# Recurrent two-score attention on one core: the linear states stored with 64 columns in place of 256

### What is the reference?

```python
xn = _layernorm(x, axis=-1)
q1, k1, q2, k2, v = (xn @ W.T, split into 16 heads of 8; q and k rotated)
s1 = jnp.einsum('bqhd,bkhd->bhqk', q1, k1)
s2 = jnp.einsum('bqhd,bkhd->bhqk', q2, k2)
pattern = jnp.where(causal[None, None], s1 / D * (s2 / D), 0.0)
y = jnp.einsum('bhqk,bkhd->bqhd', pattern, v).reshape(B, T, C)
s = y @ Wout.T
g = _silu(_L0_ffn_ref(xn, L0_ffn_Wg, L0_ffn_We))    # 8 experts, the best 2 weighted
x = x + s * g
```

### Which lines change?

The state of a group of 32 partitions is kept as 64 columns, each partition holding the 64 numbers of its own head. The `k2` columns are copied into four mostly zero blocks of 32 (`k2h`, one head's 8 columns in each), and the increments of the four heads of a group are accumulated into the same 64 columns by four matmuls. The from-state product takes the head-masked `q2Th`, one matmul of 64 columns for each head, in place of one of 256 columns with `q2T`; `q2T` goes away. The scores of a call are now issued ahead of all its from-state products.

```diff
-        q2T = four("q2T", [P, P])
-        q2Th = two("q2Th", [P, GH, P])
+        q2Th = four("q2Th", [P, GH, P])
+        k2h = four("k2h", [P, NG, GH, GH * D])
-        dS = four("dS", [P, NSUB, GH * ZF])
-        S_lo = [sb(f"S_lo{c}", [P, GH * ZF]) for c in range(NCH)]
-        S_mid = [sb(f"S_mid{c}", [P, GH * ZF]) for c in range(NCH)]
+        dS = four("dS", [P, NSUB, ZF])
+        S_lo = [sb(f"S_lo{c}", [P, ZF]) for c in range(NCH)]
+        S_mid = [sb(f"S_mid{c}", [P, ZF]) for c in range(NCH)]
...
 def increments(at, c):
+                pe.wait_ge(k2h_ready, at(1))
-                for u in range(NSUB if c < NCH - 1 else 1):
-                    rows = slice(u * SUB, (u + 1) * SUB)
-                    for gr in range(NG):
-                        mm = pe.matmul(p_ds[32 * gr:32 * gr + 32, u, :],
-                                       rot[b][rows, 3 * C + 32 * gr:3 * C + 32 * gr + 32],
-                                       kv[b][rows, gr * GH * ZF:(gr + 1) * GH * ZF],
-                                       start=True, stop=True, skip_group_check=True)
+                for h in range(GH):
+                    for u in range(NSUB if c < NCH - 1 else 1):
+                        rows = slice(u * SUB, (u + 1) * SUB)
+                        for gr in range(NG):
+                            mm = pe.matmul(p_ds[32 * gr:32 * gr + 32, u, :], k2h[b][rows, gr, h, :],
+                                           kv[b][rows, (gr * GH + h) * ZF:(gr * GH + h + 1) * ZF],
+                                           start=(h == 0), stop=(h == GH - 1), skip_group_check=True)
...
 def from_state(...):
-                mm = pe.matmul(p_z[half][to, gi * GH * ZF:(gi + 1) * GH * ZF], q2T[c % 4][rows, cols], S[rows, :],
-                               start=(gi == 1), stop=True, skip_group_check=True)
+                mm = pe.matmul(p_z[half][to, (gi * GH + h) * ZF:(gi * GH + h + 1) * ZF], q2Th[c % 4][rows, h, cols],
+                               S[rows, :], start=(gi == 1 and h == 0), stop=True, skip_group_check=True)
...
 def scores_and_states(at, c, gi):
-                for u in range(NSUB):
-                    for half in range(2):
-                        if exists(at):
+                if exists(at):
+                    for u in range(NSUB):
+                        for half in range(2):
                             score(at, c, gi, half, u)
-                        if exists(old):
-                            from_state(old, co, 1 - gi, half, u)
+                if exists(old):
+                    for h in range(GH):
+                        for u in range(NSUB):
+                            for half in range(2):
+                                from_state(old, co, 1 - gi, half, u, h)
...
 def mask_state(at, c):
-                for r in range(GH):
-                    cols = slice(r * ZF, (r + 1) * ZF)
-                    cp = nc.scalar.activation(dS[c][:, 0:us, cols], p_ds[:, 0:us, cols], ACT.Copy,
-                                              scale=cst[:, C_HEAD + r:C_HEAD + r + 1])
+                cp = nc.scalar.copy(dS[c][:, 0:us, :], p_ds[:, 0:us, :])
...
+            def spread_k2(at, c):
+                act.wait_ge(rot_ready[1], at(1))
+                if is_peeled(at, 0, 1):
+                    act.wait_ge(k2h_zero, 4)
+                heads = k2h[c % 4][:, :, :, :].rearrange("p g h (r j) -> p g (h r) j", r=GH)[:, :, 0:GH * GH:GH + 1, :]
+                nc.scalar.copy(heads, rot[c % 4][:, 3 * C:4 * C].rearrange("p (g h j) -> p g h j", g=NG, h=GH)).then_inc(k2h_ready, 1)
...
 def front(at, c):
-                nc.scalar.copy(q2T[c % 4][:, :], p_tt[:, P:2 * P]).then_inc(q2T_ready, 1)
...
 def step(at, c):   # ScalarE
                 run(front, at, c, 0)
+                run(spread_k2, at, c, 0)
...
 # GpSimd, once at the start
+            for b in range(4):
+                nc.gpsimd.memset(k2h[b][:, :, :, :], 0.0).then_inc(k2h_zero, 1)
```

More of the change, by code:

```diff
@@ L140, in attention_moe_kernel @@
         p_qk = bank[0]
-        p_ds = bank01[:, :, 0:GH * ZF]
+        p_ds = bank01[:, :, 0:ZF]
         p_vl = p_y = p_out = bank[1]
@@ L157, in attention_moe_kernel @@
         y_mm, out_mm = sem("y_mm"), sem("out_mm")
-        q2T_ready = sem("q2T_ready")
+        k2h_zero, k2h_ready = sem("k2h_zero"), sem("k2h_ready")
         mask_ok, w_bits_ok = sem("mask_ok"), sem("w_bits_ok")
@@ L267, in transpose_x @@
                 if not is_peeled(at, 0, 2):
-                    pe.wait_ge(q2T_ready, at(-1))
+                    pe.wait_ge(q2Th_ready, at(-1))
                 pe.transpose(p_tt[:, 2 * P:3 * P], xn[c % 2][:, :], ident).then_inc(x_mm, 1)
@@ L390, in score, with from_state @@
                 mm = pe.matmul(p_s2[half][cols, gi * GH * SUB:(gi + 1) * GH * SUB], k2T[p][rows, cols],
-                               q2Th[p][rows, :, cols], start=True, stop=True, skip_group_check=True)
+                               q2Th[c % 4][rows, :, cols], start=True, stop=True, skip_group_check=True)
                 if u == NSUB - 1:
                     mm.then_inc((s2_first if gi == 0 else s2_mm)[half], 1)
-            def from_state(at, c, gi, half, u):
+            def from_state(at, c, gi, half, u, h):
                 if c == 0 and u == 0:
@@ L403, in from_state @@
                 to = slice((u ^ half) * SUB, ((u ^ half) + 1) * SUB)
-                mm = pe.matmul(p_z[half][to, gi * GH * ZF:(gi + 1) * GH * ZF], q2T[c % 4][rows, cols], S[rows, :],
-                               start=(gi == 1), stop=True, skip_group_check=True)
-                if u == NSUB - 1 and gi == 1:
+                mm = pe.matmul(p_z[half][to, (gi * GH + h) * ZF:(gi * GH + h + 1) * ZF], q2Th[c % 4][rows, h, cols],
+                               S[rows, :], start=(gi == 1 and h == 0), stop=True, skip_group_check=True)
+                if u == NSUB - 1 and gi == 1 and h == GH - 1:
                     mm.then_inc(z_first[half], 1)
@@ L423, in scores_and_states @@
                     if gi == 0:
-                        pe.wait_ge(q2T_ready, old(1))
+                        pe.wait_ge(q2Th_ready, old(1))
                         if co == 0:
@@ L594, in front @@
                 for r in range(GH):
-                    head = nc.scalar.activation(q2Th[c % 2][:, r, :], p_tt[:, P:2 * P], ACT.Copy,
+                    head = nc.scalar.activation(q2Th[c % 4][:, r, :], p_tt[:, P:2 * P], ACT.Copy,
                                                 scale=cst[:, C_HEAD + r:C_HEAD + r + 1])
                 head.then_inc(q2Th_ready, 1)
-                nc.scalar.copy(q2T[c % 4][:, :], p_tt[:, P:2 * P]).then_inc(q2T_ready, 1)
             def copy_y(at, c):
```

### What does the profiler show before the change?

The page is one execution under the profiler, slowest core; times in us unless marked ns, Lnnn a source line. Parts: engine busy times, 40 slices in busy tenths (PEclk is TensorE's granted clock), DMA queues, the critical chain, the costliest instruction groups (busy, mean ns, idle before and its releaser), DMA issues.

```text
span 257.2 us, 11735 instructions
## 1 busy us (share of the span) xinstructions
PE 244.2 (95%) x4290; PEld 166.7 (65%) x4290; DVE 231.0 (90%) x736; ACT 214.5 (83%) x900; POOL 218.7 (85%) x373
## 2 busy tenths in 40 slices
PE   6959999999999999999999999999999999999882
PEld 2325567766766777666767777766766777766551
DVE  0797999999999999999999999999999999998572
ACT  2477988899989998899989998898989998997831
POOL 2698999789988999889988999889988999887421
PEclk9998999999999999999999999999999999999997
DMA  5910000000000000000000000000000000000000
GB/s 135 320 41 5 0 4 3 13 15 6 13 13 10 15 14 13 13 10 11 13 10 13 14 15 13 13 14 4 15 13 10 15 14 13 13 14 13 14 23 20
DMA packets 11111, 6.03 MB, mean 23 GB/s; under 512 B 944, under 2 KB 11056, under 8 KB 11056
## 3 DMA queue, kind: packets, MB, share of 16 engines
q1 hardware_dynamic: 10624, 5.09, 6.9%
q10 hardware_dynamic: 432, 0.20, 0.3%
HBM read 3.19 MB, written 2.10 MB: 21 GB/s over the span
## 4 chain that ended last, share of the span: by engine, by line
PE 85%; issue 5%; SPq 3%; DMA 2%; ACT 1%; DVE 1%; POOL 0%; POOLq 0%; DVEq 0%; ACTq 0%
PE bank L390 13%; PE bank L454 13%; PE bank L471 10%; PE bank L293 10%; PE bank L295 7%; PE bank L294 7%; PE bank L379 7%; PE bank L288 4%; PE bank L315 3%; PE bank L270 3%; PE bank L481 2%; PE bank L328 2%; DMA x_sb<-in_L_attn_x 2%; SPq L237 2%; PE bank L364 1%
## 5 line engine op out<-in xcount | busy, mean ns | idle before, releaser
L558 ACT ACTIVATE wF<-bank,exp_chosen 128x128 f32<-128x128 f32 x256 | 81.7, 497 | 19.6 <-PE bank L295 15.7
L662 POOL TENSOR_TENSOR kv<-rot,vl 128x1024 f32<-128x1024 f32 x32 | 62.5, 1954 | 0.1
L888 DVE TENSOR_TENSOR qZ<-bank,rot 128x512 f32<-128x512 f32 x64 | 41.2, 686 | 4.7 <-PE bank L454 4.0
L767 DVE TENSOR_TENSOR trig<-bank,cst 128x512 f32<-128x512 f32 (+2 forms) x96 | 42.3, 495 | 3.0 <-PE bank L288 3.0
L390 PE MATMUL bank<-q2Th,k2T 32*64 32x256 f32 x512 | 43.5, 399 | 1.2 <-ACT q2Th L595 0.9
L868 DVE TENSOR_TENSOR s2m<-bank,cst 128x512 f32<-128x512 f32 x64 | 42.9, 671 | 0.0
L454 PEld LDWEIGHTS bank<-kv,s2m 64*64 64x64 f32 x2048 | 33.3, 134 | 14.1 <-issue 14.0
L293 PE MATMUL bank<-w_hi,xnT_hi 128*128 128x512 f32 (+1 forms) x84 | 39.9, 475 | 0.3 <-issue 0.3
L844 DVE TENSOR_REDUCE f<-wF 128x128 f32<-128x1024 f32 x32 | 38.6, 1207 | 0.1
L454 PE MATMUL bank<-kv,s2m 64*64 64x64 f32 x2048 | 38.0, 221 | 0.6 <-issue 0.6
L595 ACT ACTIVATE q2Th<-bank,cst 128x128 f32<-128x128 f32 x128 | 36.8, 385 | 0.0
(11 more groups left out here) (79 smaller groups left out, 550.3 us busy)
## 6 DMA issues: line engine op xcount, KB each, us to landing
out<-res SPq DMA_DIRECT2D x32, 64.0 KB, 1.5
x_sb<-in_L_attn_x SPq DMA_DIRECT2D x7, 256.0 KB, 4.5
w_e<-in_L_ffn_We SPq DMA_DIRECT2D x1, 512.0 KB, 4.0
x_sb<-in_L_attn_x SPq DMA_DIRECT2D x1, 192.0 KB, 2.4
cst<-shape_consts SPq DMA_DIRECT2D x1, 166.5 KB, 3.1
w_raw<-in_L_attn_Wk ACTq DMA_DIRECT2D x1, 64.0 KB, 2.2
x_sb<-in_L_attn_x SPq DMA_DIRECT2D x1, 64.0 KB, 2.0
w_raw<-in_L_attn_Wv ACTq DMA_DIRECT2D x1, 64.0 KB, 2.6
```

Of the source, the lines that this page charges most:

```text
L558: mul = nc.scalar.activation(wF[c % 2][:, :, e], p_f[:, (e - half * EB) * C:(e - half * EB + 1) * C], ACT.Copy, scale=exp_chosen[c % 2][:, ...
L662: nc.gpsimd.tensor_tensor(kv[c % 4][:, :].rearrange("p (h d i) -> p h d i", h=H, d=D), k1.unsqueeze(2).to_broadcast([P, H, D, D]), v.unsqu ...
L767: return nc.vector.tensor_tensor(trig[:, :, cols].rearrange("p s (n i) -> p s n i", i=D), qk.unsqueeze(1).to_broadcast([P, 2, n, D]), tab. ...
L888: nc.vector.tensor_tensor(qZ[c % 2][:, half * BANK:(half + 1) * BANK].rearrange("p (s d i) -> p s d i", d=D, i=D), p_z[half][:, :].rearran ...
```

### What were the times without the change?

| | before |
|---|---|
| time, median of 3 runs | 258.72 us (258.47 to 259.63) |
| the profiled execution: its own time / its span | 258.97 us / 257.2 us |
| TensorE matmuls busy | 244.2 us (95%), 4290 records |
| VectorE busy | 231.0 us (90%) |
| GpSimd busy | 218.7 us (85%) |
| ScalarE busy | 214.5 us (83%) |
| mean granted TensorE clock, share of full | 0.987 |
| last chain of waits, share of TensorE | 85% |

### Did it help?

Slower: a run takes 18.6% more time than it did.

The changed kernel takes 309.68 us (median of 4 runs, 306.32 to 317.05), against 259.18 us before; the prediction was 273 us. The ratio of 1.186, with a 95% interval of 1.176 to 1.196, compares undisturbed executions alone (here 306.3 to 310.3 us), and the profiled one, 312.13 us with a span of 310.3 us, is a somewhat disturbed one.

A forecast was written before the change was run, and what follows sets the result against it. The prediction took TensorE to set the pace: 258.7 us, plus 10 for the order of the calls, plus 5 for the increments, less 1 for the lighter ScalarE, is about 273 us, with a range of 259 to 289 us.

The forecast's parts named there:

- TensorE sets the pace, and what is taken from ScalarE and GpSimd lies beside the path: TensorE's matmuls are in flight for 95% of the span; less ScalarE and GpSimd work gains nothing, or a microsecond at most.
- From-state products wait for the scores' second pass, 10 us: In each call, from-state products wait until the scores' second pass is placed: 0.27 us per call, 17 us; 10 us taken.
- Shortness alone seems cheap, 18 ns a record: On TensorE, 64 records of 64 columns on four array tiles took 1.16 us, about 18 ns each.
- The increments cost nothing to 0.56 us per chunk, 5 us in all: Increments go from 16 to 64 records: 0.56 us more per chunk, or nothing if eight tiles share them; 5 us taken.
- two mechanisms that gave 0 and 18: For the increments: eight tiles share them at the old column rate, no cost; or 18 ns per record, 18 us.
- The way to "not slower": Short matmuls pack eight tiles densely, ScalarE delivers head-masked queries sooner: near 256 us; chances 0.12 faster, 0.09 within 0.5%.

### Why was the prediction wrong?

The prediction gave 273 us, with 259 to 289 as its range and slower as by far the likeliest side. The direction was right and the size was not: the kernel went from 259.2 to 309.7 us.

- The main cause is the number of TensorE's instructions in the dense part of each chunk, and it works in two ways. Splitting every 256-column product of the increments and of the states in four raised the matmul records from 4290 to 6978. About half of the loss is time in which TensorE works: in most chunks a call of scores and from-state products takes 0.98 us in place of 0.62, the increments 0.78 to 0.87 us in place of 0.59. The other half is standstill while the next 256 instructions are brought: 22 stops, 23.1 us in all in the profiled run, against 3 stops and 0.9 us before. With the from-state products alone split the kernel took 284.15 us, with the increments alone split 283.58, each 24 us more than the kernel before beside it.
- "TensorE sets the pace, and what is taken from ScalarE and GpSimd lies beside the path" was right. ScalarE's idle time before the weighting of the experts grew from 19.6 to 75.3 us, and its 19 us of saved work bought nothing.
- "From-state products wait for the scores' second pass, 10 us" was wrong. With only the order changed, the four scores of a call ahead of its from-state products, the ratio to the kernel before was 1.000 (0.997 to 1.004), and in the changed kernel's trace the products start 0.02 us after the scores. The 10 us were set down for the wrong reason: the call grows by 0.36 us because of the split. With the from-state products alone split, the longer calls make about 18 us of the 24.
- "Shortness alone seems cheap, 18 ns a record" is the step that mis-sized the calls: on its strength the split of the from-state products got no term at all, where it cost 18 us. That rate was read from the block products, a run of equal short matmuls. In a call, 40 records took 0.98 us, 24 ns each. With all new products cut to half their columns a call still took 0.96 us, so in a call it is the count that is paid for.
- "The increments cost nothing to 0.56 us per chunk, 5 us in all" was right for the array: 0.19 us in three chunks of four, 5 us. There is luck in it, as the 5 us were a choice between two mechanisms that gave 0 and 18. But with only the increments split, the kernel took 283.58 us, 24 us more. Of the missing 19 us, 16 are additional stops for instructions, a term that the prediction didn't have. It counted the new records and asked what each costs on the array, never whether they could be supplied.
- The way to "not slower", eight tiles packed as densely as before and ScalarE delivering sooner, found no support. ScalarE did deliver its part with less work, and TensorE was the later one.

The parts add up. The two profiled spans are 53 us apart. A chunk without a stop takes 8.2 us in place of 7.2 in three chunks of four, and 7.4 in place of 7.2 in every fourth, which makes some 26 us over the 32 chunks, 18 of them in the calls and 5 in the increments as the split kernels priced them; the additional stops make 22. In the changed kernel's profile the granted clock also fell to half (0.51, the level of 1.2 GHz) for two more stretches of 3.4 us, from 35.2 and from 267.3 us, each as one of the stops ended; by estimate they cost 3.4 us at most.

Left open: why the last round of from-state products in a call comes 0.3 us late and one by one, whether with the head-masked queries or the plain ones, and what the changed kernel would gain without its stops. Two orders of TensorE's steps cut them to 3.5 and 5.4 us with the same instructions, but other waits took their place, and the kernel took 316.61 and 305.91 us.

### What carries over to other kernels?

Count the instructions of the densest stretch as well as its columns. Here TensorE ran through 256 instructions in about 2 us, and their supply set its time: splitting the increments in four added 5 us of work and cost 24. Removing work of engines that already waited for the critical one earned nothing, and it was paid for with instructions on the critical one. And a stop for which no wait is visible should be looked up in the queue that brings instructions, by its place in the instruction stream.

### What did the runs show of the hardware?

- TensorE's instructions come in transfers of 16 KB, one for 256 of its records. In all eight kernels the stops for them, 89 in sum, stand at number 193 modulo 256, and end 2.2 to 2.9 us after the start of the latest transfer; in the changed kernel no place of that grid behind a transfer was passed sooner than 2.19 us after its start. The longest in the changed kernel took 1.8 us. Parting two dense runs by 0.7 us of long matmuls cut them from 23.1 to 3.5 us with the same instructions.
- Short matmuls on free tiles of the array start while long ones, placed before them, still wait for their tiles: in the changed kernel second from-state passes start at 174.10 us, the second passes of the scores, whose weights had been loaded earlier (174.02 against 174.05 us), at 174.23 us. The Trainium skill, TensorE: Matmul & The Clock Gate, section The mechanism, describes weight loads as pulled ahead in a reorder window but matmuls as strictly in order of start; on the second point this trace differs, if the order of the loads is that of the program, and the measurement decides.
- In a call of 40 records the width of the from-state products hardly counted: at 32 columns it took 0.96 us, at 64 columns 0.98 us. In the increments on four tiles it did: 32 records of the increments took 0.39 us at 32 columns and 0.58 us at 64, as long as 8 records of 256 columns.
- The granted clock can fall behind such stops: in the kernel with only the increments split it stood at half for 3.4 us from 61.8 us on, 1.5 us behind a stop of 2.0 us.
